# The end of an attention and expert kernel: last attention rows kept on the chip, and the last experts' products added by TensorE

### What does this kernel compute?

```python
h = _layernorm(x) * (1 + ca) + sa
x = x + ga * attn(h, Wqkv, bqkv, Wo, bo)        # softmax(q k^T / sqrt(8)) v, then Wo
h = _layernorm(x) * (1 + cb) + sb
probs = softmax(h @ router_w.T)                 # 8 experts
topk_vals, topk_idx = top_k(probs, 2)
topk_w = topk_vals / (topk_vals.sum(-1, keepdims=True) + 1e-06)
combined = (h @ expert_weights)[topk_idx]
ffn = ((combined + probs[topk_idx]) * topk_w).sum(over the two)
x = x + gb * ffn
```

### What was edited?

- The last tile's attention rows are saved in two halves (attn_half_saved, attn_saved). TensorE transposes them into a bank of the scores, VectorE divides by the sums there (last_inv, last_rows), TensorE transposes back, and VectorE copies the values (last_valsT). write_attn and read_attn of the last tile are gone.
- TensorE adds the eight weighed products of a tile with eight matmuls with the identity, accumulated in PSUM (sum_experts), for the tiles T-4 to T-1; VectorE adds the base (add_experts). GpSimd's last mix_eight and mix_two and VectorE's mix_last are gone.
- The last tile has coefficients of its own (coef_last) and its first expert pieces are in ps_side and bank 2; banks and orders on PE, ACT and DVE are new. The warm-up matmuls go from 4 + 5 to 2.

```diff
 def save():    # ACT
-    nc.scalar.activation(attn[...], ps_attn[:], ACT.Copy).then_inc(ev["attn_saved"], 1)
+    nc.scalar.activation(attn[:, 0:4]..., ps_attn[:, 0:4 * R], ACT.Copy).then_inc(ev["attn_half_saved"], 1)
+    nc.scalar.activation(attn[:, 4:8]..., ps_attn[:, 4 * R:8 * R], ACT.Copy).then_inc(ev["attn_saved"], 1)
...
 tiles(act, tile)
 save()
-write_attn(act, T, (0, 1))
 weigh(T - 4, 2)
 ...
 weigh(T - 3, 2)
+weigh(T - 3, 3)
 router(T - 1)
-weigh(T - 3, 3)
+router(T)
 for piece in range(4):
     weigh(T - 2, piece)
-router(T)
 weigh(T - 1, 2)
 weigh(T - 1, 3)
 store_last()
...
 # PE, finish()
+def sum_experts(y):
+    for piece in range(4):
+        reached(pe, weighted_done[piece], y + 1)
+    for e in range(NE):
+        mm = nc.tensor.matmul(tail_sum(y), ident[:], weighted[:, y % 2, e, :], start=(e == 0), stop=(e == NE - 1))
+    mm.then_inc(ev["experts_summed"], 1)
...
 c_project(ps_side, T - 1, (T - 2) // TB)
 experts(T - 4, 2)
 experts(T - 4, 3)
+for i in range(JH):            # waits for the halves of attn
+    mm = nc.tensor.transpose(ps_scores[0:R, 2, i * P:(i + 1) * P], attn[:, i, :], ident[:])
 experts(T - 3, 0)
 experts(T - 3, 1)
+reached(pe, ev["last_rows_done"], 1)
+for g in range(G):
+    mm = nc.tensor.transpose(ps_attn[:, 3 * P + g * R:3 * P + (g + 1) * R], last_rows[...], ident[0:R, 0:R])
 c_transpose(ps_side[:, P:2 * P], T - 1)
-experts(T - 3, 2)
-experts(T - 3, 3)
+c_project(ps_attn, T, (T - 1) // TB)
 c_logits(ps_side[:, P:3 * P], T - 1, 0)
+experts(T - 3, 2)
+experts(T - 3, 3)
+sum_experts(T - 4)
 experts(T - 2, 0)
-experts(T - 2, 1)
-experts(T - 2, 2)
-experts(T - 2, 3)
-keep_warm(4, tail_bank(5)[:, 0:P])
-reached(pe, ev["attn_saved"], T)
-c_project(ps_attn, T, (T - 1) // TB)
-keep_warm(5, tail_bank(5)[:, 0:P])
+keep_warm(2, tail_bank(5)[:, 2 * P:3 * P])
 c_transpose(ps_attn[:, P:2 * P], T)
+experts(T - 2, 1)
 c_logits(ps_attn[:, P:3 * P], T, 1)
+experts(T - 2, 2)
+experts(T - 2, 3)
+sum_experts(T - 3)
 experts(T - 1, 0) ... experts(T - 1, 3)
+reached(pe, ev["out_done"], T - 3)
+sum_experts(T - 2)
+reached(pe, ev["out_done"], T - 2)
+sum_experts(T - 1)
...
 # DVE, last(), new order
+c_x1(ps_side, T - 1, 0);  last_values();  c_x1hat(T - 1, 0);  last_valsT();  c_h2T(..., T - 1, 0)
+c_x1(ps_attn, T, 1);  c_logits(ps_side, T - 1);  c_x1hat(T, 1);  c_router_top(T - 1)
+c_h2T(ps_attn, T, 1);  c_router_weights(T - 1);  c_logits(ps_attn, T)
+add_experts(T - 4);  c_router_base(T - 1);  c_router_top(T);  c_router_weights(T);  last_coef()
+add_experts(T - 3);  last_weigh(0), last_weigh(1);  c_router_base(T)
+add_experts(T - 2);  add_experts(T - 1)
...
 # POOL, end
-mix_eight(T - 3, 0);  mix_two(T - 4, T - 3, 0)
+rstd(T, ...)
 router_tail(T - 1)
 router_coef(T - 1)
-rstd(T, ...);  mix_eight(T - 2, 1);  mix_two(T - 3, T - 2, 1);  mix_eight(T - 1, 0);  mix_two(T - 2, T - 1, 0)
```

More of the change, by code:

```diff
@@ L203, in adaln_block @@
         mixed = sb("mixed", [P, D])
-        tail_pairs = sb("tail_pairs", [P, 2, 2, D])
-        tail_four = sb("tail_four", [P, 2, D])
-        tail_sum = sb("tail_sum", [P, D])
+        coef_last = sb("coef_last", [P, NE])
+        last_inv = sb("last_inv", [R, 2 * G, JH])
+        last_rows = sb("last_rows", [R, 2 * G, JH, hd])
         base = sb("base", [P, 2, D])
@@ L218, in adaln_block @@
         bias_cols_loaded = sem("bias_cols_loaded")
-        out_stored, out_last = sem("out_stored"), sem("out_last")
+        out_stored = sem("out_stored")
         k_written, q_written, k_loaded, q_loaded = sem("k_written"), sem("q_written"), sem("k_loaded"), sem("q_loaded")
@@ L234, in adaln_block @@
             coef0_done coef1_done coef_done
-            tail_mix_done base_done mix4_done mix2_done mixed_done out_done
+            attn_half_saved last_rowsT_done last_inv_done last_rows_done last_valsT_done experts_summed base_done mix4_done mix2_done mixed_done out_done
         """.split()
@@ L275, in tail_bank, with tail_piece, tail_sum @@
             return ps_scores[:, n // 2, (n % 2) * HALF:(n % 2 + 1) * HALF]
-        TAIL_BANKS = {(T - 4, 2): 0, (T - 4, 3): 1, (T - 3, 0): 2, (T - 3, 1): 3, (T - 3, 2): 4, (T - 3, 3): 5,
-                      (T - 2, 0): 0, (T - 2, 1): 1, (T - 2, 2): 2, (T - 2, 3): 3,
-                      (T - 1, 0): 4, (T - 1, 1): 5, (T - 1, 2): 0, (T - 1, 3): 1}
+        TAIL_BANKS = {(T - 4, 2): 0, (T - 4, 3): 1, (T - 3, 0): 2, (T - 3, 1): 3, (T - 3, 2): 0, (T - 3, 3): 1,
+                      (T - 2, 0): 2, (T - 2, 1): 3, (T - 2, 2): 0, (T - 2, 3): 1, (T - 1, 1): 2, (T - 1, 2): 3, (T - 1, 3): 0}
+        LAST_ROWS = ps_scores[0:R, 2, :].rearrange("r (i n m) -> r n i m", i=JH, n=2 * G)
+        def tail_piece(y, piece):
+            return ps_side if (y, piece) == (T - 1, 0) else tail_bank(TAIL_BANKS[y, piece])
+        def tail_sum(y):
+            place = (y - (T - 4)) // 2
+            return tail_bank(4 + y % 2)[:, place * D:(place + 1) * D]
         def write_q(eng, n1, copies=range(6)):
@@ L397, in _ @@
             tiles(sp, tile)
-            write_attn(sp, T, (2, 3))
-            read_attn(T)
             for y in range(T - 4, T - 1):
@@ L517, in _ @@
             gated_x(T - 1, T)
-            mix_eight(T - 3, 0)
-            mix_two(T - 4, T - 3, 0)
+            rstd(T, moments2, var_eps2, rstd2, "moments2_done", "var2_done", "rstd2_done")
             router_tail(T - 1)
             router_coef(T - 1)
[L522 to L526, removed]
         @block.scalar
@@ L562, in weigh @@
             def weigh(y, piece):
-                y1, ring, ps, (e0, e1) = y + 1, y % 2, tail_bank(TAIL_BANKS[y, piece]), PIECES[piece]
+                y1, ring, ps, (e0, e1) = y + 1, y % 2, tail_piece(y, piece), PIECES[piece]
+                factors = coef_last if y == T - 1 else coef
                 reached(act, experts_done[piece], y1)
                 reached(act, ev["coef_done"], y1)
-                reached(act, ev["mix4_done"], y1 - 2)
+                if y < T - 2:
+                    reached(act, ev["mix4_done"], y1 - 2)
+                else:
+                    reached(act, ev["experts_summed"], y - (T - 3))
                 for e in range(e0, e1):
                     ins = nc.scalar.activation(weighted[:, ring, e, :], ps[:, 4 * P - (e1 - e) * D:4 * P - (e1 - e - 1) * D], ACT.Copy,
-                                               scale=coef[:, e:e + 1])
+                                               scale=factors[:, e:e + 1])
                 ins.then_inc(weighted_done[piece], 1)
@@ L574, in save @@
                 reached(act, a_written, 64 * (T - 1))
-                nc.scalar.activation(attn[:].rearrange("p j r -> p (j r)"), ps_attn[:], ACT.Copy).then_inc(ev["attn_saved"], 1)
+                nc.scalar.activation(attn[:, 0:4].rearrange("p j r -> p (j r)"), ps_attn[:, 0:4 * R], ACT.Copy)\
+                    .then_inc(ev["attn_half_saved"], 1)
+                nc.scalar.activation(attn[:, 4:8].rearrange("p j r -> p (j r)"), ps_attn[:, 4 * R:8 * R], ACT.Copy)\
+                    .then_inc(ev["attn_saved"], 1)
             def store_last():
-                reached(act, out_last, 1)
+                reached(act, ev["out_done"], T)
                 act.dma_start(out_tiles[T - 1], out_all[:, T - 1, :]).then_inc(out_stored, 16)
@@ L903, in experts @@
                 def experts(y, piece):
-                    c_experts(tail_bank(TAIL_BANKS[y, piece]), y, y // TB, y % 2, piece)
+                    c_experts(tail_piece(y, piece), y, y // TB, y % 2, piece)
+                def sum_experts(y):
[4 more added lines that the diff above has]
+                    mm.then_inc(ev["experts_summed"], 1)
                 reached(pe, weighted_done[1], T - 3)
@@ L909, in finish @@
                 experts(T - 4, 3)
+                reached(pe, ev["attn_half_saved"], 1)
+                for i in range(JH):
+                    if i == 4:
+                        reached(pe, ev["attn_saved"], T)
+                    mm = nc.tensor.transpose(ps_scores[0:R, 2, i * P:(i + 1) * P], attn[:, i, :], ident[:])
+                mm.then_inc(ev["last_rowsT_done"], 1)
                 experts(T - 3, 0)
                 experts(T - 3, 1)
+                reached(pe, ev["last_rows_done"], 1)
@@ L912, in finish @@
+                for g in range(G):
+                    mm = nc.tensor.transpose(ps_attn[:, 3 * P + g * R:3 * P + (g + 1) * R],
+                                             last_rows[:, 2 * g:2 * g + 2].rearrange("r h i d -> r (h i d)"), ident[0:R, 0:R])
+                mm.then_inc(ev["last_valsT_done"], 1)
                 c_transpose(ps_side[:, P:2 * P], T - 1)
-                experts(T - 3, 2)
-                experts(T - 3, 3)
+                c_project(ps_attn, T, (T - 1) // TB)
                 c_logits(ps_side[:, P:3 * P], T - 1, 0)
@@ L916, in finish @@
                 reached(pe, weighted_done[2], T - 3)
+                experts(T - 3, 2)
+                reached(pe, weighted_done[3], T - 3)
+                experts(T - 3, 3)
+                sum_experts(T - 4)
```

(80 more changed lines are left out.)

### What did one profiled run look like?

How to read it: one execution, slowest core, us unless ns; L and a number is a source line. 1 busy time by engine, 2 the same in 40 slices (tenths; PEclk the granted TensorE clock), 3 DMA queues, 4 the chain that set the end, 5 groups by cost and what they waited for, 6 DMA issues and landing times. The chain is left out here.

```text
span 556.1 us, 14357 instructions
## 1 busy us (share of the span) xinstructions
PE 519.1 (93%) x4064; PEld 215.3 (39%) x4064; DVE 362.8 (65%) x1271; ACT 494.8 (89%) x571; POOL 219.2 (39%) x429
## 2 busy tenths in 40 slices
PE   7488889999999999999999999999999999999983
PEld 6233333334343434343433333343434343433352
DVE  4435457677867666677767667677676666664466
ACT  1279989999999999999999999999999999998962
POOL 1223233344443334444443343444433344443335
PEclk9999999999999999999999999999999999999997
DMA  4573333333333333333333333333333332333010
GB/s 100 128 199 90 89 96 78 77 97 88 89 90 89 96 98 84 76 78 93 88 90 90 98 93 83 72 88 91 88 89 95 98 86 65 91 96 84 17 32 14
DMA packets 85497, 48.44 MB, mean 87 GB/s; under 512 B 61508, under 2 KB 76240, under 8 KB 85456
## 3 DMA queue, kind: packets, MB, share of 16 engines
q1 hardware_dynamic: 70162, 43.07, 30.0%
q10 hardware_dynamic: 15294, 4.82, 3.8%
HBM read 32.91 MB, written 14.94 MB: 86 GB/s over the span
## 5 line engine op out<-in xcount | busy, mean ns | idle before, releaser
L547 ACT ACTIVATE probs<-ps_scores 128x1024 f32<-128x1024 f32 x512 | 485.8, 1028 | 42.9 <-DMA q_scr<-qk_parts 19.6
L735 PE MATMUL ps_attn<-probs,values 128*32 128x512 f32 x2048 | 248.1, 599 | 0.4 <-issue 0.4
L717 PE MATMUL ps_scores<-query_stack,key_stack 32*128 32x512 f32 x1024 | 130.7, 500 | 17.5 <-ACT probs L547 11.4
L717 PEld LDWEIGHTS ps_scores<-query_stack,key_stack 32*128 32x128 f32 x1024 | 49.4, 183 | 167.9 <-ACT probs L547 164.1
L422 POOL TENSOR_SCALAR var_eps<-moments 128x1 f32<-128x1 f32 x64 | 12.3, 192 | 222.7 <-DVE moments L1078 149.5
L735 PEld LDWEIGHTS ps_attn<-probs,values 128*32 128x32 f32 x2048 | 54.0, 109 | 110.5 <-issue 110.3
L765 PE MATMUL ps_side<-experts_gated,h2T 128*128 (+1 forms) x228 | 74.7, 409 | 0.0
L1067 DVE RECIPROCAL sums_inv<-sums 128x128 f32<-128x128 f32 x32 | 30.5, 952 | 32.5 <-DMA attnT<-a_scr 32.5
L1074 DVE TENSOR_TENSOR x<-ps_side,x_gated 128x128 f32<-128x128 f32 x31 | 9.0, 292 | 60.8 <-PE ps_side L765 57.2
L1150 DVE TENSOR_TENSOR weighted<-ps_side,coef 128x256 f32<-128x256 f32 x114 | 46.5, 408 | 2.4 <-PE ps_side L765 2.4
L471 POOL TENSOR_TENSOR mix<-weighted 128x512 f32<-128x512 f32 x31 | 39.7, 1280 | 0.0
(11 more groups left out here) (129 smaller groups left out, 498.9 us busy)
## 6 DMA issues: line engine op xcount, KB each, us to landing
key_stack<-k_scr SPq DMA_DIRECT2D x128, 128.0 KB, 2.7
query_stack<-q_scr SPq DMA_DIRECT2D x121, 64.0 KB, 2.2
q_scr<-qk_parts SPq DMA_DIRECT2D x188, 32.0 KB, 2.0
k_scr<-qk_parts SPq DMA_DIRECT2D x64, 64.0 KB, 1.7
a_scr<-attn ACTq DMA_DIRECT2D x126, 18.0 KB
sums<-a_scr SPq DMA_DIRECT2D x32, 64.0 KB, 2.1
attnT<-a_scr SPq DMA_DIRECT2D x32, 64.0 KB, 2.2
out_dram<-out_all ACTq DMA_DIRECT2D x29, 64.0 KB, 1.8
```

Source lines behind the costliest of these rows:

```text
L547: nc.scalar.activation(probs[:, k % RING, g, :], ps_scores[:, slot(k, g), :], ACT.Exp, scale=SCALE)\
L717: mm = nc.tensor.matmul(out_, key_stack[p0:p0 + 32, parity, 2 * k:2 * k + 2, :].rearrange("p j r -> p (j r)"), query_stack[p0:p0 + 32, par ...
L735: mm = nc.tensor.matmul(ps_attn[q:q + 32, :], values[:, parity, g, k, :], probs[:, k % RING, g, h * HALF:(h + 1) * HALF], start=(k == 0), ...
```

### How long did it take before?

| | us |
|---|---|
| median of 3 runs | 556.71 (555.5 to 557.04) |
| the profiled execution, its own time | 557.98 |
| its span | 556.1 |
| PE busy / ACT busy / DVE busy / POOL busy | 519.1 / 494.8 / 362.8 / 219.2 |
| the attention loop's last PE matmuls end about | 534.2 |
| last VectorE addition ends, its store is issued | 554.1 |

### Did it help?

Run time stayed within half a per cent, down by 0.33%.

The changed kernel took 555.08 us (median of 15 runs) against 557.08 us of the kernel before (15 runs beside it): a ratio of 0.9967, 95% interval 0.9954 to 0.998, so 0.33% faster, about 1.8 us (the two medians differ by 2.0). The profiled execution took 556.37 us and has a span of 554.2 us.

What follows compares the result with a forecast made beforehand. TensorE was taken to bound the last pass: from 534.12, 18.9 us of work, about 1 us of waits and a 0.29 add end at 554.3 against 554.11 before, 0.2 us later; forecast 556.9 us, range 554.2 to 559.6.

Steps and rivals of the forecast that it cites:

- TensorE would become the bound of the end: Last pass: four sums of eight 128x128 matmuls add 8.4 us to TensorE, which then becomes the bound.
- the last tile's values would come about 3 us earlier: Last tile's attention rows: with no store and load between, its values are available about 3 us earlier.
- TensorE's clock would stay up: End of last pass: with TensorE kept busy the clock stays near full, against 0.55 granted between 546.6 and 550.3 before.
- the sum of TensorE's work: TensorE from 534.12: 18.9 us of work to 553.0, then about 1 us of waits and a 0.29 add, ending at 554.3.
- VectorE's operations get longer under GpSimd's adds: Last pass: the change removes GpSimd's large adds, under which VectorE rows get longer; no size given.
- The coefficients of the last tile: Last tile: coefficients ready by 549.6, so its weighing isn't what ends last.
- The strongest way to the other side: Last two sums: the clock falls to 0.55, their 4.2 us double, about 561.1 us; slower by over 0.3% had chance 0.28.

### Why was the prediction wrong?

The main cause of the measured gain: the last tile's chain no longer runs through VectorE operations that wait for GpSimd's adds, and it has lost the round trip of its rows through DRAM; TensorE's sums, which end last now, give part of both back. Measured from the projection of tile T-1 to the issue of the last store, with nothing but GpSimd's adds cut to 8 columns the kernel before went from 20.03 to 18.40 us; with the rows kept on the chip besides, to 16.03; with TensorE's sums in the place of those adds and of VectorE's own four, to 17.70. So -1.63, -2.37 and +1.67 make the -2.33 us of the changed kernel. Both parts were needed: with the rows on the chip alone it was 19.27 us, with the sums alone 18.93. In time the changed kernel took 555.08 us against 557.08.

Point by point:

- That TensorE would become the bound of the end was right. In the changed kernel its sums for two tiles done twice, 3.58 us more of its work, moved the last store by 3.58 us.
- That the last tile's values would come about 3 us earlier was right in kind: valsT began at 537.69 instead of 541.32, 3.6 us earlier. But TensorE, now late itself, transposed the x1hat of 540.7 only at 542.27.
- That TensorE's clock would stay up was right: 1.00 through the whole stretch, where before it was granted 0.55 between 546.6 and 550.3. In the kernel before that low clock cost nothing: ten more warm-up matmuls brought the last experts from 3.61 to 1.97 us and left the stretch at 20.02 us, for their weighing waited for the coefficients. What it would have cost the changed kernel, where TensorE ends last, no run shows.
- The step that failed is the sum of TensorE's work, 18.9 us and 1 us of waits, which gave an end 0.2 us later and a forecast of no change. It was mis-sized by 2.7 us. The chain of the changed kernel holds the sums at 7.14 us (1.78 + 1.78 + 3.58) where 8.4 were taken, the experts at 5.8 where 6.7 were taken (26 of their 28 passes; the other two ran while TensorE waited for h2T), the eight row transposes at 0.87 for 1.2; everything else, waits included, is within 0.3. From 534.27 to 551.50 that is 17.2 us instead of 19.9. The forecast was 556.9 us, slightly slower, and 555.08 was measured: inside the stated range of 554.2 to 559.6, but faster. The gain of 0.33% has an interval from 0.20 to 0.46%, so that it is a gain is clear, and that it is more than 0.3% is not.
- Why it was mis-sized: a pass was taken as the length of a group over its count, 1.05 us for 8, which is 0.13. But a group's length is more than its passes. In the kernel before, a group of 10 of the same matmuls took:

```profile
542.06 1.28 PE L604 MATMUL ps_scores<-ident 128*128 128x128 f32 x10
```

So two passes more cost 0.23 us, 0.115 each. In the changed kernel a sum and the group behind it are:

```profile
539.61 1.95 PE L917 MATMUL ps_scores<-weighted,ident 128*128 128x128 f32 x16
...
541.39 0.60 PE L772 MATMUL ps_scores<-experts_gated,h2T 128*128 128x256 f32 x2
```

The sum's row lasts until 541.56, but the next group starts at 541.39, 1.78 us after the sum did: 0.111 us a pass. Where groups follow one another without a gap, these last 0.17 us of each are not paid. The Trainium skill (TensorE: Matmul & The Clock Gate, Step-by-step: what each phase is for) says that the drain of one matmul overlaps the fill of the next. The trace agrees as far as it can, with these 1.78 us from start to start against a length of 1.95; the ends of TensorE's rows are modelled.

- That VectorE's operations get longer under GpSimd's adds was said, but left without a number and out of the sum. It was 1.5 us of the old chain: x1hat 1.28 for 0.35, router_p 0.56 for 0.23, pair_sum 0.40 for 0.14. In the way the sum was built, from TensorE's work, it didn't need to be in it; but it is what decides whether the rows on the chip are worth anything without the sums (0.76 us, or 2.37 with the adds made small).
- The coefficients of the last tile were expected by 549.6 and were there at 547.36. They weren't last, as forecast: TensorE's last two sums ran until 551.5.
- The strongest way to the other side, the clock falling for the last two sums, did not happen.

The stretch is 2.33 us shorter but the span only 1.9: from the issue of the last store to the end of the span it is 1.95 us before and 2.3 after. Of the eight kernels profiled the three with sums on TensorE showed 2.28 to 2.30 there, the five without them 1.95 to 2.02. What takes these 0.3 us was not tried and stays open.

### What carries over to other kernels?

An engine whose adds are off the critical path can still sit on it: look at whether VectorE rows of one form have two lengths, and whether the long ones end together with a GpSimd row. When a chain is made to run earlier it meets other neighbours, so a saving that looks clear (here 2.4 us with GpSimd's adds made small) can shrink to a third (0.8 beside the full adds) until the neighbour is gone. And cost a stream of matmuls by the difference of two group lengths, not by length over count: over 64 passes the error was 1.3 us.

### What did the runs show of the hardware?

- A VectorE operation that reads only SBUF can be held until a GpSimd add running at the time has ended, even when it is itself small. With the rows on the chip and GpSimd still adding, `coef`, 128x8, started at 547.28, 0.01 us ahead of a GpSimd add of 1.26 us, and took 1.30 us instead of 0.28; x1hat took 1.28 instead of 0.35 in the kernel before. With the add at 8 columns (0.19 us), x1hat took 0.34 us beside it. Not all are held: the max of `top_p` (0.17 us at 545.53, beginning with GpSimd's add of 545.55) and the reciprocal at 544.54 (0.16 us, under the add from 544.21) kept their length in the kernel with the rows alone on the chip; `pair_eps`, a tensor-scalar operation of one column in SBUF, kept its 0.15 us in the kernel before, at 540.28 under the add from 540.25 to 540.71; and so did operations that read PSUM in the kernel before (h2T 0.41 us at 545.88, under the add from 545.46). The Trainium skill names the two kinds that collide (GPSIMD Engine Reference, Key points: VectorE instructions in a 2-port mode or with two SBUF inputs) and says that they "will interfere/block eachother" (Advanced Engine Details and Errata, Mode Summary). The traces agree for pair_sum and coef_last, with two SBUF inputs. x1hat, router_p and coef are tensor-scalar operations from SBUF to SBUF, which the same Mode Summary gives as a condition of the 2-port mode; in which mode they ran no trace shows. What was held waited to the end of the add (within 0.1 us), rather than go at a slower pace.
- An fp32 matmul of 128x128 stands in the trace as two passes, of 0.111 us each when they follow one another at a granted clock of 1.00 (16 passes in 1.78 us); one of 128x256 as two of 0.215 us (6 in 1.29).
